# Attention in a fused layer on one core: five value groups of another cut, heads side by side, maxima turned by VectorE, and two waits placed together

## What was changed

- The nine units of a head are cut anew. Each part now holds neighbouring query blocks (`q0`, `q0+1`, ...) where it held every second one; a head has 12 parts where it had 15, and 2 parts of one block where it had 4. The diagonal blocks stay eight for each head.
- `st_scores_of` fills both heads of a unit at once, part by part: the heads' matmuls alternate, on partitions 0 to 63 and 64 to 127. One wait for the banks of both stands ahead of it. Before, one head was filled with all its parts, then the other, each behind its own wait.
- The value groups are still five, cut as unit 0, then pairs. A part of two or more query blocks takes one matmul for each parity (stride of two blocks): 44 matmuls in a step where there were 30.
- The maxima are no longer turned by TensorE and copied from PSUM by VectorE: VectorE transposes `m_parts` (128x32) in 32x32 blocks within SBUF, and eight small transfers place it where there were two.
- The order of TensorE's work in a step is the string `ORDER` (`m` a unit for maxima, `s` a unit for exponentials, `p` a value group). Where an `m` and an `s` stand next to each other, both waits are placed ahead of the first of them.
- ScalarE copies the output after six exponentials where it did after four.

```diff
 ST_UNITS = [
     ((0, 0, 4),),
-    ((0, 1, 4),),
-    ((5, 6, 1), (1, 2, 3)),
+    ((0, 4, 4),),
     ((1, 1, 4),),
-    ((6, 6, 1), (2, 2, 3)),
-    ((6, 7, 1), (2, 3, 3)),
-    ((4, 4, 2), (3, 4, 2)),
-    ((7, 7, 1), (3, 3, 3)),
-    ((5, 5, 2), (4, 5, 2)),
+    ((2, 2, 4),),
+    ((3, 3, 4),),
+    ((4, 4, 4),),
+    ((7, 7, 1), (1, 5, 3)),
+    ((6, 6, 2), (2, 6, 2)),
+    ((5, 5, 3), (3, 7, 1)),
 ]
-PV_GROUPS = ((0, 1), (2, 3), (4, 5), (6, 7), (8,))
+PV_GROUPS = ((0,), (1, 2), (3, 4), (5, 6), (7, 8))
-PV_BEHIND = {3: 0, 5: 1, 7: 2}
-PV_NEXT = {0: 3, 1: 4}
+COPY_AT = 6
+ORDER, PV_LATE = "smmspmsmpsmmspmsmmspsmmspm", 2
...
+                    for g in range(4):
+                        sp.dma_start(rows[:, :, g, :], m_turn[j % 2][g * 32 + h * 16:g * 32 + h * 16 + 16, :])\
+                            .then_inc(m_in[j % SLOTS], 16)
...
-                nc.vector.tensor_copy(m_rows[j % 2][:], max_ps[(j + 1 + e) % MAX_SETS][0:32, 0, 0:P])\
-                    .then_inc(max_taken, 1)
+                nc.vector.transpose(m_turn[j % 2][:], plain(m_parts[:])).then_inc(m_turned, 1)
...
-            def turn_maxima(t, j, e):
-
-                at_least(pe, m_done, (t + 1) * 3)
-                at_least(pe, max_taken, (t + 1) * EVENTS + e + 1 - MAX_SETS)
-                nc.tensor.transpose(max_ps[(j + 1 + e) % MAX_SETS][:, 0, 0:P], plain(m_parts[:]), ident[:])\
-                    .then_inc(max_scores, 1)
-
-            def st_scores_of(t, j, n):
+            def st_banks_free(t, own):
+
+                at_least(pe, exp_done, t * UNITS + 2 * own + 2 - ST_RING)
+
+            def st_scores_of(t, j, own):
...
+                    at, cut = at_columns(unit, part), kb == q0
+                    to = [st_ps[(2 * own + h) % ST_RING][:, at:at + blocks * P] for h in range(2)]
+                    for h in range(2):
+                        rows = slice(h * HALF_P, h * HALF_P + STACK)
+                        mm = nc.tensor.matmul(to[h], k_st[s][rows, kb * P:(kb + 1) * P],
+                                              q_st[s][rows, q0 * P:(q0 + blocks) * P], start=True, stop=not cut)
...
+                            weights = probs[:, own * 2 + h, at:at + blocks * P].rearrange("k (q x) -> k q x", x=P)
+                            for first in range(min(2, blocks)):
+                                p, cols = (q0 + first) % 2, (q0 + first) // 2 * P
+                                rows = (p * 2 + h) * 32
+                                count = (blocks - first + 1) // 2
+                                mm = nc.tensor.matmul(
+                                    o_ps[rows:rows + 2 * HD, cols:cols + count * P].rearrange("r (q x) -> r q x", x=P),
+                                    v_pair[j % 2][:, kb, h, :], weights[:, first::2, :], start=own == 0,
+                                    stop=(own, part) == LAST_OF[p])
...
+                for what, after in zip(ORDER, ORDER[1:] + " "):
+
+                    both = not waited and what + after in ("ms", "sm")
+                    if (what == "m" and not waited or both) and maxima:
+                        max_set_free(t, e)
+                    if (what == "s" and not waited or both) and late:
+                        st_banks_free(t - 2, own)
+                    waited = both
```

More of the change, by code:

```diff
@@ L53 @@
 TURN_AT = 4
-EVENTS = len(MAX_UNITS) + 1
+EVENTS = len(MAX_UNITS)
 MAX_SETS = 2
@@ L73 @@
 assert sum(n for unit in ST_UNITS for _, _, n in unit) == QB * (QB + 1) // 2
-assert UNITS % ST_RING == 0 and EVENTS == 13
-PV_GROUPS = ((0, 1), (2, 3), (4, 5), (6, 7), (8,))
+assert UNITS % ST_RING == 0 and EVENTS % MAX_SETS == 0
+PV_GROUPS = ((0,), (1, 2), (3, 4), (5, 6), (7, 8))
 PV_STEP = len(PV_GROUPS)
-PV_BEHIND = {3: 0, 5: 1, 7: 2}
-PV_NEXT = {0: 3, 1: 4}
+COPY_AT = 6
+ORDER, PV_LATE = "smmspmsmpsmmspmsmmspsmmspm", 2
+assert ORDER.count("m") == EVENTS and ORDER.count("s") == HEAD_UNITS and ORDER.count("p") == PV_STEP
+LAST_OF = [max((own, part) for own, unit in enumerate(ST_UNITS) for part, (_, q0, n) in enumerate(unit)
+               if q0 % 2 == p or n > 1) for p in range(2)]
 def group_of(unit):
@@ L185, in layer_kernel @@
         neg_max = b("neg_max", [P, 2, QB])
-        m_parts = b("m_parts", [P, P], F32R)
-        m_rows = [b(f"m_rows{r}", [32, P]) for r in range(2)]
+        m_parts = b("m_parts", [P, 32], F32R)
+        m_turn = [b(f"m_turn{r}", [P, 32]) for r in range(2)]
         pick = b("pick", [P, 2, P], BF16)
@@ L277, in layer_kernel @@
         m_done = sem("m_done")
+        m_turned = sem("m_turned")
         small_made = sem("small_made")
@@ L381, in place_maxima @@
             def place_maxima(t, j):
-                sp.wait_ge(max_taken, (t + 1) * EVENTS + (0 if isinstance(t, int) and t == STEPS - 1 else TURN_AT) + 1)
+                sp.wait_ge(m_turned, t + 1)
                 for h in range(2):
                     rows = plain(q_st[j % SLOTS][h * HALF_P + DATA:h * HALF_P + STACK, :])
-                    sp.dma_start(rows.rearrange("a (q x) -> a q x", x=P), m_rows[j % 2][h * 16:h * 16 + 16, :])\
-                        .then_inc(m_in[j % SLOTS], 16)
+                    rows = rows.rearrange("a (q g x) -> a q g x", g=4, x=32)
+                    for g in range(4):
+                        sp.dma_start(rows[:, :, g, :], m_turn[j % 2][g * 32 + h * 16:g * 32 + h * 16 + 16, :])\
+                            .then_inc(m_in[j % SLOTS], 16)
             def store_output(t, j):
@@ L573, in _ @@
             make(nc.gpsimd.memset(hide_q[:], 0.0))
-            make(nc.gpsimd.memset(plain(m_parts[:]), 0.0))
             for r in range(2):
                 make(nc.gpsimd.memset(v_pair[r][:], 1.0))
-            pool.wait_ge(small_made, 6)
+            pool.wait_ge(small_made, 5)
             for h in range(2):
@@ L599, in _ @@
                     base=-HALF_P, pattern=[[1, P]], channel_multiplier=-1))
-            pool.wait_ge(small_made, 18)
+            pool.wait_ge(small_made, 17)
             stack_constants([3])
@@ L603, in _ @@
             rotated_lo(NBLK // 2 - 1, 1)
+            pool.wait_ge(v_free, 2 + NBLK * ST)
             def values_of(t, j):
@@ L611, in negated @@
             def negated(t, j):
-                own, parts = row_max[j % 2], m_parts[:, 0:32].rearrange("p (h a q) -> p h a q", h=2, a=2)
+                own, parts = row_max[j % 2], m_parts[:].rearrange("p (h a q) -> p h a q", h=2, a=2)
                 pool.wait_ge(max_joined, t + 1)
-                at_least(pool, max_taken, t * EVENTS + TURN_AT + 1)
+                at_least(pool, m_turned, t)
                 pool.sem_inc(pool_waited, 1)
@@ L627, in step @@
                 values_of(t, j)
-            pool.wait_ge(v_free, 2 + NBLK * ST)
             for_steps(pool, step)
@@ L737, in step @@
             def step(t, j):
-                exps(t, range(0, 4))
+                exps(t, range(0, COPY_AT))
                 if not (isinstance(t, int) and t == 0):
                     output(t, j)
-                exps(t, range(4, UNITS))
+                exps(t, range(COPY_AT, UNITS))
             for_steps(act, step)
@@ L865, in sum_recips, with turned @@
                 nc.vector.reciprocal(sums, sums).then_inc(recip_done, 1)
-            def turned(t, j, e):
-                dve.wait_ge(max_scores, (t + 1) * EVENTS + e + 1)
+            def turned(t, j):
+                dve.wait_ge(m_done, (t + 1) * 3)
                 if isinstance(t, int):
-                    at_least(dve, m_in[(j - 2) % SLOTS], (t - 2) // SLOTS * 32 + 32 if t >= 2 else 0)
+                    at_least(dve, m_in[(j - 2) % SLOTS], (t - 2) // SLOTS * 128 + 128 if t >= 2 else 0)
                 else:
-                    dve.wait_ge(m_in[(j - 2) % SLOTS], (t - j) * 8 + (j - 2) // SLOTS * 32 + 32)
-                nc.vector.tensor_copy(m_rows[j % 2][:], max_ps[(j + 1 + e) % MAX_SETS][0:32, 0, 0:P])\
-                    .then_inc(max_taken, 1)
+                    dve.wait_ge(m_in[(j - 2) % SLOTS], (t - j) * 32 + (j - 2) // SLOTS * 128 + 128)
+                nc.vector.transpose(m_turn[j % 2][:], plain(m_parts[:])).then_inc(m_turned, 1)
             def join(t, j):
@@ L883, in step @@
             def step(t, j):
-                e = 0
-                for qb, c, w in MAX_UNITS:
-                    if e == 1 and not (isinstance(t, int) and t == 0):
+                behind = not (isinstance(t, int) and t == 0)
+                for e, (qb, c, w) in enumerate(MAX_UNITS):
+                    if e == 1 and behind:
                         join(t - 1, j - 1)
-                    if e == TURN_AT:
-                        turned(t - 1, j - 1, e)
-                        e += 1
+                    if e == TURN_AT and behind:
+                        turned(t - 1, j - 1)
                     dve.wait_ge(max_scores, t * EVENTS + e + 1)
-                    nc.vector.tensor_reduce(row_max[j % 2][:, c, :, qb:qb + 1], max_ps[(j + e) % MAX_SETS][:, :, 0:w],
```

(70 more changed lines are left out.)

## What the kernel has to compute

```python
scores = jnp.einsum('bqhd,bkhd->bhqk', xq, xk) * scale          # B 2, T 1024, 32 heads of 16
scores = jnp.where(causal[None, None], scores, NEG_INF)
probs = jax.nn.softmax(scores.astype(jnp.float32), axis=-1)
out = jnp.einsum('bhqk,bkhd->bqhd', probs, xv).reshape(B, T, C)
return out @ wo.T
```

## Where the time went without the edit

| what | before |
|---|---|
| time, median of 3 runs | 1227.62 us |
| the profiled execution: its time, its span | 1225.97 us, 1224.2 us |
| TensorE matmul busy | 1151.5 us (94% of the span) |
| VectorE busy | 755.3 us (62%) |
| ScalarE busy | 508.8 us (42%) |
| GpSimd busy | 111.5 us (9%) |
| mean granted TensorE clock | 0.975 |
| chain that ended last, by engine | PE 84%, DVE 10%, ACT 2%, DMA 2% |

### Profiler output for the unedited kernel

One profiled execution on the slowest core, in us unless ns is written; L12 is line 12 of the kernel. 1 busy time (PEld: TensorE's weight loads), 2 busy tenths in 40 slices (PEclk: granted clock), 3 DMA queues, 4 the chain that ended last, 5 costly groups with the idle time before them and its releaser, 6 DMA issues.

```text
span 1224.2 us, 23896 instructions
## 1 busy us (share of the span) xinstructions
PE 1151.5 (94%) x8577; PEld 833.3 (68%) x8577; DVE 755.3 (62%) x1106; ACT 508.8 (42%) x919; POOL 111.5 (9%) x215
## 2 busy tenths in 40 slices
PE   7999879999999999999998989999999999999996
PEld 5788646555555555555555568888888888887885
DVE  6555575767677767776777365565656475647445
ACT  4222114666666666666666442233222223132220
POOL 1236300000000000000000010100001000100001
PEclk9999856999999999999999989999999999999999
DMA  7676843333333323333355421001200120000000
GB/s 248 203 236 207 245 128 94 71 71 71 69 66 64 66 60 57 70 70 70 78 156 164 155 77 44 1 1 52 86 1 1 52 78 9 1 1 35 0 0 34
DMA packets 56814, 97.62 MB, mean 80 GB/s; under 512 B 5056, under 2 KB 22976, under 8 KB 56768
## 3 DMA queue, kind: packets, MB, share of 16 engines
q1 hardware_dynamic: 56768, 97.02, 29.4%
HBM read 58.46 MB, written 38.01 MB: 79 GB/s over the span
## 4 chain that ended last, share of the span: by engine, by line
PE 84%; DVE 10%; ACT 2%; DMA 2%; issue 1%; POOL 1%; SPq 0%; POOLq 0%; DVEq 0%; ACTq 0%
PE psum L1110 48%; PE psum L1216 13%; PE psum L1194 8%; PE psum L1163 8%; DVE row_max L892 7%; PE psum L1170 2%; PE psum L1199 2%; ACT probs L723 2%; PE psum L1197 1%; PE psum L1178 1%; DMA qk_parts<-rot_lo 1%; PE psum L1309 1%; DVE res L1004 0%; DMA x_raw<-xT 0%; DVE x_lo L824 0%
## 5 line engine op out<-in xcount | busy, mean ns | idle before, releaser
L892 DVE TENSOR_REDUCE row_max<-psum 128x2 f32<-128x1024 f32 (+3 forms) x384 | 355.2, 956 | 164.4 <-PE psum L1170 120.0
L723 ACT ACTIVATE probs<-psum 128x512 f32<-128x512 f32 x576 | 306.4, 597 | 226.4 <-PE psum L1194 129.0
L1194 PE MATMUL psum<-q_st,k_st 50*128 50x128 f32 (+3 forms) x960 | 203.1, 385 | 6.5 <-ACT probs L723 6.2
L1163 PE MATMUL psum<-k_st,q_st 48*128 48x512 f32 (+3 forms) x768 | 176.8, 426 | 20.3 <-DVE row_max L892 20.0
L1216 PE MATMUL psum<-probs,v_pair 128*32 128x384 f32 (+3 forms) x1920 | 175.7, 438 | 0.2 <-ACT probs L723 0.2
L1163 PEld LDWEIGHTS psum<-k_st,q_st 48*128 48x128 f32 x768 | 90.5, 194 | 122.5 <-DVE row_max L892 66.4
L1194 PEld LDWEIGHTS psum<-q_st,k_st 50*128 50x128 f32 x960 | 124.5, 191 | 22.8 <-ACT probs L723 15.0
L987 DVE TENSOR_TENSOR hid<-psum,hid 128x512 f32<-128x512 f32 x56 | 38.7, 691 | 152.3 <-PE psum L1110 152.3
L774 ACT ACTIVATE hid<-psum 128x512 f32<-128x512 f32 x56 | 33.5, 598 | 206.8 <-PE psum L1110 189.0
L1199 PE MATMUL psum<-hide_q,pick 64*128 64x128 bf16 x512 | 89.0, 220 | 0.0
L1110 PE MATMUL psum<-nx_hi,u_hi 128*128 128x512 f32 x224 | 87.4, 390 | 1.6 <-DVE hid L987 1.6
(11 more groups left out here) (115 smaller groups left out, 1684.1 us busy)
## 6 DMA issues: line engine op xcount, KB each, us to landing
qk_parts<-rot_hi SPq DMA_DIRECT2D x32, 512.0 KB, 5.1
q_st<-qk_parts SPq DMA_DIRECT2D x64, 192.0 KB, 4.3
k_st<-qk_parts SPq DMA_DIRECT2D x64, 192.0 KB, 4.6
qk_parts<-rot_lo SPq DMA_DIRECT2D x16, 512.0 KB, 5.6
attn_raw<-o_sb SPq DMA_DIRECT2D x64, 128.0 KB, 2.5
recip<-sum_recip SPq DMA_DIRECT2D x16, 256.0 KB
attn<-attn_raw SPq DMA_DIRECT2D x16, 256.0 KB
res<-x SPq DMA_DIRECT2D x4, 1024.0 KB, 5.7
```

Source lines behind the costliest of these rows:

```text
L723: nc.scalar.activation(probs[:, n, :], st_ps[n % ST_RING], ACT.Exp, scale=SCALE)\
L892: nc.vector.tensor_reduce(row_max[j % 2][:, c, :, qb:qb + 1], max_ps[(j + e) % MAX_SETS][:, :, 0:w], AX.X, ALU.max).then_inc(max_taken, 1)
L1163: mm = nc.tensor.matmul(to[:, h, 0:w], q_st[s][rows, qb * P:(qb + 1) * P], k_st[s][rows, c * BLK:c * BLK + w], start=True, stop=c != qb // 4)
L1194: mm = nc.tensor.matmul(to.rearrange("k (q x) -> k q x", x=P), k_st[s][rows, kb * P:(kb + 1) * P], queries, start=True, stop=q0 != kb)
```

## Timing with the edit

Slower: a run takes 1.8% more time than it did.

The changed kernel takes 1249.8 us (median of four runs, 1245.0 to 1253.4) against 1227.6 us: a ratio of 1.018 with a 95% interval of 1.013 to 1.023. It is slower by 1 to 2%, outside the predicted range and on the other side of no change.

A forecast was written before the change was run, and what follows sets the result against it. TensorE's order was taken as the bound of a 16.12 us attention step; 0.33 + 0.3 + 0.7 - 0.3 - 0.1 = 0.9 us, with some 0.15 us more, gave about 34 us over 32 steps: 1193 us, between 1168 and 1222.

The forecast's parts named there:

- the 14 additional value matmuls of a step: In the attention step's values: 14 more matmuls, with uneven parities in the last two groups, cost an estimated 0.3 us.
- The merged waits move little either way: 0.1 us lost: In the attention step: placing waits together was said to change little, at a loss of 0.1 us a step.
- ScalarE 5 us of slack in a step: In steady attention: ScalarE's eighteen exponentials come to 10.8 us of a 16.12 us step, leaving some 5 us free.
- the forecast 1193 us: Whole changed kernel: predicted time 1193 us, between 1168 and 1222, with chance 0.80 of being faster.
- The rest of the sum: Attention step without merged waits: 0.33, 0.3 and 0.7 us gained, 0.3 us lost, some 0.15 us more gained.
- Turning by VectorE: In the attention step: TensorE's turning of the maxima is removed, 0.33 us, and the wait of 0.45 us ahead of it.
- heads side by side: In the exponential scores: fewer parts and both heads' matmuls running together take an estimated 0.7 us off a step.
- the values' new cut: In the values, 4.6 us a step: same columns for the fuller parity, no gain; additional matmuls cost 0.3 us.
- the new order: In the attention step: value groups lying better between reductions gain some 0.15 us more.
- The idle time: TensorE's 0.45 us wait ahead of the turning: 0.3 us a step counted as won, part moving to the next maximum unit.
- The strongest way to the other side: Attention: 28 additional value loads and matmuls unhidden, merged waits holding TensorE, together 1.3 us a step; 1237 us; slower: chance 0.13.

## Review

### Why the prediction was wrong

The change is slower for two reasons, and both are shown: waits for VectorE and ScalarE were merged where each had stood by itself, and the attention loop's instructions were loaded anew at each jump back. With the waits taken apart alone the kernel took 1194.4 us and was faster than the one before; with the loop moved alone, so that nothing was reloaded, it took 1223.0 us and was level with it. So the merging is the main cause. The kernels side by side (the loop stretch is the time from step 4 to step 31; a block is 256 instructions of TensorE, and the position was moved by idle increments at the start):

| kernel | blocks that the loop touches | jumps with a stall | loop stretch | whole kernel | ratio to the kernel before on the same chip |
|---|---|---|---|---|---|
| before | 7 | 0 | 434.9 us | 1227.6 us | 1 |
| before, loop moved | 8 | 5 | 492.4 us | 1281 to 1308 us | 1.044 |
| changed | 8 | 6 | 459.6 us | 1249.8 us | 1.018 |
| changed, loop moved | 7 | 0 | 424.2 us | 1223.0 us | 0.994 |
| changed, waits apart | 8 | 3 | 405.8 us | 1194.4 us | 0.975 |
| changed, waits apart, loop moved | 7 | 0 | 389.6 us | 1195.0 us | 0.970 |

Without either, the loop stretch is 45.3 us shorter than before. The merged waits add 34.6 us and the reloading at six jumps 35.4 us, together 24.7 us more than before. The split depends on what is taken out first: with the waits taken apart alone, the stretch fell by 53.7 us, since only three jumps stalled then.

- **Instruction loading was not in the prediction at all; this is the first step that failed.** It summed durations of steps and took the 14 additional value matmuls of a step for 0.3 us of TensorE's time. With the rest they also lengthened the loop from 1574 to 1713 instructions and put it across 8 blocks of 256 where it had lain in 7. The instruction queue then loaded 84 packets where it had loaded 28, TensorE stood for 3.2 to 3.8 us at each of six jumps back, and its granted clock was halved afterwards. Moving the unchanged loop into 7 blocks, by 116 idle increments at the start, took the packets to 30 and the kernel to 1223.0 us. The same increments in the kernel before moved its loop into 8 blocks and made it 4.4% slower. The Trainium skill, page "Runtime: NRT & Kernel Launch", section "Instruction fetch mechanics", states that TensorE's instruction memory has 2048 instructions, refilled 256 at a time, and that a taken jump to a block outside the current window of two stalls; eight blocks are 2048. The traces agree with the stall and with the block. They differ in two things: the kernel before jumped back over a loop in seven blocks with no gap, and with no packet on the instruction queue from 280 to 660 us; and a loop of 1713 instructions was reloaded although 2048 would hold it. One block loaded ahead, past the loop's end, would make nine; the count of nine packets in a pass fits that, and no run tried it.
- **"The merged waits move little either way: 0.1 us lost" was the second step that failed.** Where maxima and exponential scores stood next to each other, TensorE waited for both ahead of the first. It cost 1.3 us a step: 15.7 us merged against 14.4 us apart. The prediction granted ScalarE 5 us of slack in a step. That slack is an average: four times a step TensorE came to such a place before ScalarE had freed the bank, by up to half a microsecond. With the waits merged, the maxima ahead of the scores, which need no bank of ScalarE, waited too. TensorE idled 1.8 us a step for ScalarE with the waits merged and 0.4 us with them apart. With the waits taken apart and nothing else altered the kernel took 1194.4 us, 0.975 of the kernel before; part of that comes from fewer reloads (56 packets). That it lies beside the forecast 1193 us is chance: a larger gain than forecast and three reloads, which were not in the forecast, nearly cancel.
- **The rest of the sum had the right sign and was too small.** Turning by VectorE, heads side by side, the values' new cut and the new order were forecast at 1.2 us a step together, without the merging. They brought 16.1 - 14.4 = 1.7 us. TensorE was busy for 60.02 us of a pass before and idle for 4.47; with the waits apart, in 7 blocks, it was busy for 55.75 us and idle for 1.89. The pass of the kernel before:

```profile
396.80:461.29 64.49, 60.02 (x720) 36.61 (x720) 45.45 (x57) 40.44 (x77) 4.33 (x17) 1.00 0.33 66
```

- **Where the 1.7 us lie.** Over 16 steady steps of both traces, the time from each matmul's start to the next one's, less the idle time, was added up by what it fills (us a step, before and then with the waits apart). The exponential scores took 5.1 and 4.2, so the new cut and the heads side by side won 0.9 where 0.7 was forecast; which of the two won it is not shown. The values took 5.0 and 5.0, so the additional matmuls cost TensorE nothing, where 0.3 was forecast. The maxima took 4.6 and 4.7. The turning took 0.3 and is gone. The idle time fell from 1.1 to 0.5, about 0.7 won (0.3 and, from the order, 0.15 were forecast): TensorE's matmuls no longer wait for VectorE's reductions. These are gone from the chain too; its shares by line from 380 to 412 us, where L1198 and L1207 are exponential scores, L1230 values, L1175 and L1182 maxima:

```profile
by line: PE psum L1230 34.5%; PE psum L1198 28.7%; ACT probs L734 15.2%; PE psum L1175 10.0%; PE psum L1207 6.6%; PE psum L1182 2.6%; issue 2.2%; ACTq L104 0.5%
```

- The strongest way to the other side, ending near 1237 us, was that the merged waits hold TensorE for the later engine and that the additional matmuls of the values cannot be hidden. It was right about the waits. It was wrong about the matmuls: the values kept their 5.0 us a step, and what the matmuls cost lay in the instructions they add.

### What to carry to other kernels

Merge two waits only where the merged unit would wait for both anyway: a wait set ahead of work that doesn't need it turns another engine's latency into idle time, at 1.3 us in a step of 15.7 here. When a change adds instructions to a long loop, compare the packets on the instruction queue and the gaps put down to issue at the jump before looking at any single operation. The position of the loop alone moved two kernels here, one by -35.4 us and one by +57.5 us in the attention loop, with the same work in each.

### What the runs showed of the hardware

- A loop that touched 7 blocks of 256 TensorE instructions was loaded once (28 to 30 packets in all, in three kernels); one that touched 8 was loaded anew, nine packets in a pass, at six of six jumps in one kernel, at five of six in another and at every second one in a third (84, 74 and 56 packets).
- At a stall of 3.2 to 3.8 us at the jump TensorE's granted clock fell from 1.0 to 0.5 (2.4 to 1.2 GHz), and stayed there for 3 to 10 us (after a double gap of 4.20 and 2.58 us once for 34 us); 20 value records took 2.36 us, not 1.29. So a stall of 3.19 us cost 5.0 us of a pass.
- 116 semaphore increments at the start of TensorE's queue let its first matmul start at 18.72 us, and 134 at 21.51 us: 0.16 us for each, an estimate from these two times.
